# Splitting attention maxima behind their transposition and moving copies and a normalization step to ScalarE, with new instruction orders

**Profile.** How to read it: one execution, slowest core, us unless ns; L and a number is a source line. 1 busy time by engine, 2 the same in 40 slices (tenths; PEclk the granted TensorE clock), 3 DMA queues, 4 the chain that set the end, 5 groups by cost and what they waited for, 6 DMA issues and landing times. The chain is left out here.

```text
span 842.2 us, 18967 instructions
## 1 busy us (share of the span) xinstructions
PE 761.9 (90%) x6218; PEld 513.1 (61%) x6218; DVE 653.3 (78%) x3015; ACT 516.2 (61%) x786; POOL 536.4 (64%) x616
## 2 busy tenths in 40 slices
...
GB/s 143 168 81 16 82 13 55 66 3 119 3 110 10 56 66 2 119 3 118 2 97 25 54 67 3 119 3 118 2 87 35 41 80 3 107 7 23 1 1 26
DMA packets 25635, 44.91 MB, mean 53 GB/s; under 512 B 3136, under 2 KB 4928, under 8 KB 25536
## 3 DMA queue, kind: packets, MB, share of 16 engines
...
## 5 line engine op out<-in xcount | busy, mean ns | idle before, releaser
L870 DVE CUSTOM_DVE_ANT_0 ps<-ps,causal 128x256 f32<-128x256 f32 (+1 forms) x1024 | 329.5, 394 | 70.4 <-PE ps L565 70.0
L1014 POOL TENSOR_SCALAR_AFFINE_SELECT pt<-pt 128x512 f32<-128x512 f32 x256 | 164.1, 656 | 99.6 <-ACT pt L729 96.6
L729 ACT ACTIVATE pt<-ps 128x768 f32<-128x768 f32 x256 | 195.5, 810 | 50.2 <-PE ps L588 49.6
L1052 POOL TENSOR_TENSOR hlo<-hf,hhi 128x512 fp32r<-128x512 f32 x128 | 163.3, 1285 | 97.1 <-ACT hhi L807 97.1
L799 ACT ACTIVATE hf<-ps,vec_sb 128x512 f32<-128x512 f32 x128 | 88.0, 688 | 146.5 <-PE ps L527 146.3
L521 PE MATMUL ps<-hhi,h_hi 128*128 128x512 f32 x512 | 158.2, 432 | 1.6 <-DVE sg L949 1.0
L527 PE MATMUL ps<-hlo,h_hi 128*128 128x512 f32 x512 | 145.8, 408 | 0.5 <-POOL hlo L1052 0.3
L870 DVE DVE_READ_ACCUMULATOR2_ANT m<- 128x1 f32 x1024 | 145.2, 142 | 0.0
L527 PEld LDWEIGHTS ps<-hlo,h_hi 128*128 128x128 f32 x512 | 101.0, 197 | 29.0 <-POOL hlo L1058 3.7
L605 PE MATMUL ps<-pt,vst 128*32 128x256 f32 (+1 forms) x2048 | 109.1, 337 | 0.0
L521 PEld LDWEIGHTS ps<-hhi,h_hi 128*128 128x128 f32 x512 | 90.8, 196 | 19.7 <-DVE sg L949 1.4
...
## 6 DMA issues: line engine op xcount, KB each, us to landing
...
```

The costliest lines, as they stand in the source:

```text
L729: nc.scalar.activation(pt[u][:, c:c + 2, :], ps[:, first:last + 1, 0:3 * P], ACT.Exp).then_inc(t_free.sem, 1)
L870: part = nc.vector.tensor_tensor_reduce(ps[:, bank, cols], ps[:, bank, cols], mask, 1.0, LOWEST, ALU.add, ALU.max, m32[:, it, c + e, u:u + 1])
L1014: nc.gpsimd.affine_select(out=diag, in_=diag, compare_op=ALU.is_ge, fill=0.0, base=0, pattern=[[0, 2], [0, 2], [1, P]], channel_multiplier ...
L1052: nc.gpsimd.tensor_tensor(h_lo[layer % 2][:, m, :], hf[:, n % 4, :], h_hi[layer % 2][:, m, :].bitcast(F32), ALU.subtract).then_inc(hlo_rea ...
```

**Timings so far.**

| | before |
|---|---|
| time, median of 3 runs | 843.29 us (840.09 to 844.63) |
| time of the profiled execution | 844.03 us |
| span of its profile | 842.2 us, mean granted TensorE clock 0.964 |
| TensorE (PE) busy | 761.9 us, 90% |
| VectorE (DVE) busy | 653.3 us, 78% |
| GpSimd (POOL) busy | 536.4 us, 64% |
| ScalarE (ACT) busy | 516.2 us, 61% |
| GpSimd `lnnorm`, L1038 | 50.1 us in 64 instructions, 795 ns each |
| ScalarE copy `hhi` 128x512, L807 | 77.8 us in 128 instructions, 619 ns each |

**Task.**

```python
scores = jnp.einsum('bhid,bhjd->bhij', Q, K) / jnp.sqrt(jnp.float32(hd))
decay = jnp.where(causal_mask, 0.0, -delta.astype(jnp.float32) ** ALPHA)
scores = jnp.where(causal_mask, -jnp.inf, scores) + decay
attn = jax.nn.softmax(scores, axis=-1)
out = jnp.einsum('bhij,bhjd->bhid', attn, V)
...
h = jax.nn.silu(_tlin(x, w1_w, w1_s)) * _tlin(x, w2_w, w2_s)
h = jax.nn.gelu(_tlin(h, h1_w, h1_s), approximate=False)
h = jax.nn.gelu(_tlin(h, h2_w, h2_s), approximate=False)
return _tlin(h, w3_w, w3_s)
...
x = _layernorm(x + _L0_attn_ref(x, ...), axis=-1)
x = _layernorm(x + _L0_ffn_ref(x, ...), axis=-1)
```

**Patch.** The maxima are transposed as plain fp32 with 16 columns in place of 32, and the split into high and low parts is done by two VectorE instructions on the transposed 16x256 tile (`mTc`, new `mTl`); each half goes out in its own DMA. The maxima have one buffer for each sequence of the pair. The four high copies of the gates (`ghi`) go from VectorE to ScalarE. The first norm's last step (`lnnorm`) goes from GpSimd to ScalarE as scale and bias; GpSimd computes the bias in two more small instructions (`neg_mean`, `shift`). All lists of steps are laid in a new order; those of GpSimd and SyncE and all of fill and drain are left out below.

```diff
--- before.py
+++ after.py
...
 PE_ORDER = [
...
-    ("wo", -1), ("s", 1, 0, 0), ("s", 1, 1, 0), ("h", 2, 0, -2), ("s", 1, 2, 0), ("h", 2, 1, -2),
-    ("s", 1, 3, 0), ("mT", 0, 0), ("h", 2, 2, -2), ("s", 1, 4, 0), ("s", 1, 5, 0), ("x1t", -1), ("h", 2, 3, -2),
...
+    ("h", 1, 1, -2), ("s", 0, 6, 0), ("atT", 1, -1), ("h", 1, 2, -2), ("s", 0, 7, 0), ("s", 1, 0, 0),
+    ("h", 1, 3, -2), ("wo", -1), ("s", 1, 1, 0), ("s", 1, 2, 0), ("h", 2, 0, -2), ("h", 2, 1, -2), ("mT", 0, 0),
+    ("s", 1, 3, 0), ("s", 1, 4, 0), ("h", 2, 2, -2), ("s", 1, 5, 0), ("x1t", -1), ("h", 2, 3, -2),
...
 ]
 ACT_ORDER = [
+    ("gelu", 1, 0, -2), ("hhi", 1, 0, -2), ("gelu", 1, 1, -2), ("hhi", 1, 1, -2), ("gelu", 1, 2, -2),
     ("hhi", 1, 2, -2), ("attT", 1, -1), ("gelu", 1, 3, -2), ("hhi", 1, 3, -2), ("gelu", 2, 0, -2),
-    ("hhi", 2, 0, -2), ("gelu", 2, 1, -2), ("gelu", 2, 2, -2), ("hhi", 2, 1, -2), ("hhi", 2, 2, -2),
-    ("x1hi", -1), ("x1c", -1), ("gelu", 2, 3, -2), ("hhi", 2, 3, -2), ("exp", 0, 0, 0), ("qhi", 0, 1),
-    ("tanh", 0, -1), ("exp", 0, 1, 0), ("exp", 0, 2, 0), ("qhi", 1, 1), ("exp", 0, 3, 0), ("exp", 0, 4, 0),
-    ("tanh", 1, -1), ("exp", 0, 5, 0), ("exp", 0, 6, 0), ("tanh", 2, -1), ("exp", 0, 7, 0), ("exp", 1, 0, 0),
-    ("exp", 1, 1, 0), ("tanh", 3, -1), ("exp", 1, 2, 0), ("exp", 1, 3, 0), ("exp", 1, 4, 0),
-    ("table", "exp", 0), ("exp", 1, 5, 0), ("exp", 1, 6, 0), ("exp", 1, 7, 0), ("attT", 0, 0), ("araw", 1, 0),
-    ("gelu", 1, 0, -1), ("hhi", 1, 0, -1), ("gelu", 1, 1, -1), ("hhi", 1, 1, -1), ("table", "gelu", 0),
-    ("gelu", 1, 2, -1),
+    ("gelu", 2, 1, -2), ("lnnorm", 1, -1), ("hhi", 2, 0, -2), ("hhi", 2, 1, -2), ("gelu", 2, 2, -2),
+    ("x1hi", -1), ("x1c", -1), ("hhi", 2, 2, -2), ("gelu", 2, 3, -2), ("hhi", 2, 3, -2), ("qhi", 0, 1),
+    ("exp", 0, 0, 0), ("tanh", 0, -1), ("exp", 0, 1, 0), ("exp", 0, 2, 0), ("qhi", 1, 1), ("exp", 0, 3, 0),
+    ("tanh", 1, -1), ("exp", 0, 4, 0), ("exp", 0, 5, 0), ("table", "exp", 0), ("ghi", 0, -1), ("exp", 0, 6, 0),
+    ("exp", 0, 7, 0), ("tanh", 2, -1), ("exp", 1, 0, 0), ("exp", 1, 1, 0), ("exp", 1, 2, 0), ("ghi", 1, -1),
+    ("exp", 1, 3, 0), ("exp", 1, 4, 0), ("tanh", 3, -1), ("exp", 1, 5, 0), ("exp", 1, 6, 0), ("ghi", 2, -1),
+    ("exp", 1, 7, 0), ("ghi", 3, -1), ("table", "gelu", 0), ("attT", 0, 0), ("araw", 1, 0),
 ]
 DVE_ORDER = [
...
-    ("smax", 0, 4, 0), ("smax", 0, 5, 0), ("anorm", 1, -1), ("smax", 0, 6, 0), ("smax", 0, 7, 0), ("max", 0, 0),
-    ("res1", -1), ("smax", 1, 0, 0), ("smax", 1, 1, 0), ("lnstat", 1, -1), ("smax", 1, 2, 0), ("smax", 1, 3, 0),
-    ("mTc", 0, 0), ("smax", 1, 4, 0), ("smax", 1, 5, 0), ("x1lo", -1), ("smax", 1, 6, 0), ("smax", 1, 7, 0),
-    ("qlo", 0, 1), ("gate", 0, -1), ("res2", -2), ("max", 1, 0), ("gmul", 0, -1), ("qlo", 1, 1), ("ghi", 0, -1),
-    ("mTc", 1, 0), ("gate", 1, -1), ("lnstat", 2, -2), ("gate", 2, -1), ("gmul", 1, -1), ("lnnorm", 2, -2),
...
+    ("gmul", 3, -2), ("smax", 0, 0, 0), ("smax", 0, 1, 0), ("smax", 0, 2, 0), ("smax", 0, 3, 0),
+    ("smax", 0, 4, 0), ("anorm", 1, -1), ("smax", 0, 5, 0), ("smax", 0, 6, 0), ("smax", 0, 7, 0),
+    ("smax", 1, 0, 0), ("res1", -1), ("smax", 1, 1, 0), ("lnstat", 1, -1), ("smax", 1, 2, 0), ("mTc", 0, 0),
+    ("mTl", 0, 0), ("smax", 1, 3, 0), ("smax", 1, 4, 0), ("smax", 1, 5, 0), ("x1lo", -1), ("smax", 1, 6, 0),
+    ("smax", 1, 7, 0), ("qlo", 0, 1), ("res2", -2), ("gate", 0, -1), ("gmul", 0, -1), ("qlo", 1, 1),
+    ("mTc", 1, 0), ("mTl", 1, 0), ("gate", 1, -1), ("lnstat", 2, -2), ("gmul", 1, -1), ("gate", 2, -1),
+    ("lnnorm", 2, -2), ("araw", 0, 0), ("gmul", 2, -1), ("vadd", 1), ("gate", 3, -1), ("anorm", 0, 0),
 ]
...
-        m32 = sb("m32", [P, 2, C, U])
-        mhl = sb("mhl", [P, 2, C, 2, U])
-        mT_sb = sb("mT_sb", [32, T], F32R)
+        m32 = [sb(f"m32_{b}", [P, 2, C, U]) for b in range(2)]
+        mT_hi = sb("mT_hi", [C * U, T], F32R)
+        mT_lo = sb("mT_lo", [C * U, T], F32R)
...
+        neg_mean, shift = sb("neg_mean", [P, TT]), sb("shift", [P, TT])
...
                     elif kind == "mTd":
-                        b = s[1]
-                        mT_ready.wait(sp, q, b + 1)
+                        _, b, lo = s
+                        (mT_lo_ready if lo else mT_hi_ready).wait(sp, q, b + 1)
                         carry(sp, "sp")
-                        sp.dma_start(qs[p][MAX_FIRST::MAX_STEP, :, b * T:(b + 1) * T].bitcast(F32),
-                                     mT_sb[:].bitcast(F32)).then_inc(m_sent.sem, 16)
+                        src = (mT_lo if lo else mT_hi)[:]
+                        sp.dma_start(qs[p][MAX_FIRST + lo * MAX_STEP::32, :, b * T:(b + 1) * T].bitcast(F32),
+                                     src.bitcast(F32)).then_inc(m_sent.sem, 16)
...
                         elif kind == "mT":
                             b = s[1]
-                            m_step.wait(pe, q, 2 * b + 2)
+                            s_free.wait(pe, q, HP * (b + 1))
                             for it in range(2):
-                                last = pe.transpose(ps[0:32, ONE, it * P:(it + 1) * P],
-                                                    mhl[:, it].rearrange("p c a u -> p (c a u)"), ident[:])
+                                last = pe.transpose(ps[0:C * U, ONE, it * P:(it + 1) * P],
+                                                    m32[b][:, it].rearrange("p c u -> p (c u)"), ident[:])
                             last.then_inc(mT_full.sem, 1)
                         elif kind == "st":
                             _, b, n = s
                             u, banks = n // 2, exp_banks(q, n)
                             if n == 0:
-                                m_sent.wait(pe, q, b + 1)
+                                m_sent.wait(pe, q, 2 * b + 2)
                             wait_exp_banks(pe, HP * b + n, q)
...
+                    elif kind == "lnnorm":
+                        l_full.wait(act, q - 1)
+                        ln_shift.wait(act, q)
+                        for j in range(TT):
+                            nc.scalar.activation(x1[:, j, :], zT[0][:, j * P:(j + 1) * P], ACT.Identity,
+                                                 bias=shift[:, j:j + 1], scale=rstd[0][:, j:j + 1]
+                                                 ).then_inc(ln_part[0].sem, 1)
...
                         if n == 0:
-                            m_step.wait(dve, q, 2 * b)
+                            mT_full.wait(dve, q - 1, b + 1)
                         carry(dve, "dve")
                         for e, bank in enumerate(max_banks(q, n)):
                             for it, cols, mask in ((1, slice(0, T), causal[:]), (0, slice(T, T + P), causal[:, P:T])):
                                 part = nc.vector.tensor_tensor_reduce(
                                     ps[:, bank, cols], ps[:, bank, cols], mask, 1.0, LOWEST,
-                                    ALU.add, ALU.max, m32[:, it, c + e, u:u + 1])
+                                    ALU.add, ALU.max, m32[b][:, it, c + e, u:u + 1])
                         part.then_inc(s_free.sem, 1)
-                    elif kind == "max":
-                        b = s[1]
-                        s_free.wait(dve, q, HP * (b + 1))
-                        mT_full.wait(dve, q, b)
-                        nc.vector.tensor_scalar(mhl[:, :, :, 0].bitcast(F32R), m32[:], -1.0, None,
-                                                ALU.mult).then_inc(m_step.sem, 1)
-                        m_step.wait(dve, q, 2 * b + 1)
-                        for it in range(2):
-                            last = nc.vector.scalar_tensor_tensor(
-                                out=mhl[:, it, :, 1], in0=m32[:, it], scalar=-1.0,
-                                in1=mhl[:, it, :, 0], op0=ALU.mult, op1=ALU.subtract)
-                        last.then_inc(m_step.sem, 1)
                     elif kind == "mTc":
                         b = s[1]
                         mT_full.wait(dve, q, b + 1)
-                        m_sent.wait(dve, q, b)
-                        nc.vector.tensor_copy(mT_sb[:], ps[0:32, ONE, 0:T]).then_inc(mT_ready.sem, 1)
+                        m_sent.wait(dve, q, 2 * b)
+                        nc.vector.tensor_scalar(mT_hi[:], ps[0:C * U, ONE, 0:T], -1.0, None, ALU.mult
+                                                ).then_inc(mT_hi_ready.sem, 1)
+                    elif kind == "mTl":
+                        b = s[1]
+                        mT_hi_ready.wait(dve, q, b + 1)
+                        m_sent.wait(dve, q, 2 * b)
+                        nc.vector.scalar_tensor_tensor(
+                            out=mT_lo[:], in0=ps[0:C * U, ONE, 0:T], scalar=-1.0,
+                            in1=mT_hi[:].bitcast(F32), op0=ALU.mult, op1=ALU.subtract
+                        ).then_inc(mT_lo_ready.sem, 1)
...
                         nc.gpsimd.tensor_scalar(ve[n][:], mv[n][:, :, 1], EPS, None, ALU.add
                                                 ).then_inc(ln_ve[n].sem, 1)
```

(131 more changed lines are left out.)

7 lines of the change are left out of this document (4 added, 3 removed), and 59 rows, old and new, of tables (PE_DRAIN, PE_FILL, PE_ORDER).

**After the run.** Run time went down by 4.8%.

The kernel after takes 802.62 us (median of 10 runs, 800.3 to 803.38) against 842.5 us before (median of 10, 839.64 to 847.17): a ratio of 0.9518 with a 95% interval of 0.9496 to 0.9541, 40 us less. The time lies outside the forecast range, on the fast side.

A forecast was written before the change was run, and what follows sets the result against it. TensorE was taken to bound the steady part, with one large wait at x1t. From 843.3 us, 24.8 us of waiting came off and about 3 us of new small waits were added: 821.5 us, range 811 to 835.

The forecast's parts named there:

- what bounds the kernel: Steady part, 300 to 420 us: TensorE busy 115.95 of 120 us; its one large wait is x1t, 24.8 us.
- why the wait goes away: Chain to x1t: about 1.5 us plus another microsecond shorter, 0.4 us cover lost; together more than the 1.77 us wait.
- the move to ScalarE: Norm's last step: GpSimd's 3.13 us become 1.1 us on ScalarE plus 0.5 us on GpSimd, about 1.5 us shorter.
- the new VectorE order: Before the statistics: residual sum follows one more group of maxima instead of two, taking another microsecond off the chain.
- the lost cover: TensorE ahead of x1t: one pair of score steps fewer to cover the chain, about 0.4 us.
- the sum: Whole kernel: 843.3 - 24.8 + about 3 us of new small waits = 821.5 us, with TensorE's own work unchanged.
- new small waits: TensorE in the 14 slots: about 3 us of small waits added in all.
- the way to the other side: ScalarE's in-order norm and gate copies make TensorE wait 2.2 us a slot: 31 us back, 850 us; slower, chance 0.06.
- the rest lies off the path: Lighter VectorE, ScalarE's added 3.6 us a slot and the maxima split's later DMA do not set the time.

**Why the prediction was too cautious.**

**The main cause of the measured gain is the wait of TensorE for the normalized rows, twice over.** In each of the 14 slots of the steady part (a slot is the time from one x1t to the next) TensorE waited 1.77 us (24.8 us in all) for the first norm, ahead of the transposition of its result (`x1t`), and after nine of these waits its clock fell to half for 3.4 us, which made the slot about 48.45 us long in place of 46.87 us. With the wait gone, a slot takes 45.06 us and the clock stays full, and the kernel went from 842.5 to 802.62 us. With that wait made long again in the new kernel, by one GpSimd instruction of about 1 us, the time is 841.42 us, as before; without this instruction it is 811.95 us. With TensorE kept busy by five useless products within the wait of the old kernel, the wait's end stayed where it was, the half-clock stretches vanished, and the slots took 46.83 us.

**Right: what bounds the kernel.** The prediction said that TensorE bounds the steady part and that x1t is its one large wait. After the change TensorE is busy for 119.47 of 120 us in the stretch from 300 to 420 us, and slots are shorter by 1.81 us against a wait of 1.77 us.

**Right in sum, off in its terms: why the wait goes away.** The prediction took 1.5 us off the chain for the move to ScalarE, 1.0 us for the new VectorE order, and 0.4 us back for the lost cover, the TensorE work that runs between the output projection and x1t. The traces show 1.03 us for the move (4.59 us became 3.56 us, since the four ScalarE instructions took 1.65 us and not 1.1; the trace has 477 to 495 ns for one, where a copy of 128x256 without a scale and a bias read from memory took 0.36 us). From the end of the output projection to the end of the statistics it was 4.62 us before and 3.25 us after, 1.37 us less. The cover is about 0.5 us less. So in the slot traced the rows arrive 0.34 us before they are wanted: it was just enough. Either part alone left a wait: 0.67 us with only the norm's step moved (815.15 us), 0.78 us with everything but that step (811.95 us).

**The step that failed: the sum held the clock constant.** It took the 24.8 us of waiting off 843.3 us and left all other work of TensorE at its length. But the lines of the trace that it rested on already showed a granted clock of 0.99, and the steady part as a whole had 0.98. These were nine stretches at half clock, each at the end of that same wait. At 48.45 - 46.87 = 1.58 us each they are 14 us, three quarters of what the prediction fell short by: it said 821.5 us, 18.9 us more than measured. The other 5 us are, by estimate, about 2 us for small waits that did not come, 1.95 us of one slot that also waited for the DMA of the maxima (1.3 us), a wait the sum had kept, and 0.8 us between the two medians of the kernel before (843.3 and 842.5 us). The Trainium skill, "TensorE: Matmul & The Clock Gate", Terms, puts the penalty of throttled time at that time x (1 - K/N), with K/N the share of clock pulses passed. By it, 3.4 us at half clock would cost 1.7 us, an estimate; the trace nearly agrees, the slots show 1.58 us.

**Also off: new small waits.** About 3 us were added for them; the new orders have 0.9 us between 120 and 740 us. That ScalarE would hold up TensorE, the way to the other side that the prediction named, did not come about, although ScalarE's busy time grew from 363.52 to 426.68 us between 140 and 700 us.

**Only partly right: the rest lies off the path.** The prediction took the four high copies of the gates to be off the path. In the new orders, putting them back on VectorE, each directly behind its gate product, costs 9 us (811.61 us). About 6 us of it is one wait: VectorE's addition of the value bias comes late, and TensorE waits 0.42 us a slot for it to leave the shared bank. The list of TensorE's waits in the kernel before has no such wait; what the copies cost there was not measured. The share of the gain that belongs to splitting the maxima behind their transposition was not isolated; it is within the 29 us that all parts without the norm's step bring together.
